# A gated cross-attention block on one core: Wq and Wk turned one by one, x of batch 0 held back, projections by column halves

## The diff under test

x of batch 0 is loaded only after Wq has landed; ctx of batch 1 goes ahead of it. Loads of x of the later batches and most stores go in pairs of tiles. Wq and Wk have a semaphore each, are turned one by one into two banks and copied one by one; the projections of batches 0 and 1 are issued in halves over the contracted columns, so each half needs only its half of the turned ctx. The orders of all five engines are rearranged; the parts up to about batch 1 are shown, and the rest is reordered in the same way. Work, products and numbers stay as they were; the two warm-up products between the weights and the projections go.

```diff
-        w_turn_bank = ffn_ps[0]
+        w_turn_bank = ffn_ps[0], ffn_ps[2]
 # SyncE: loads and stores
             def load_x(b, l):
+                if (b, l) == (0, 0):
+                    sp.wait_ge(wq_in, 16)
                 sp.dma_start(x_rows[:, b, l, :], x[b, l * P:(l + 1) * P, :]).then_inc(x_in[b][l], 16)
+            def load_x_pair(b, h):
+                sp.dma_start(x_rows[:, b, 2 * h:2 * h + 2, :], x[b, 2 * h * P:(2 * h + 2) * P, :].rearrange("(t p) n -> p t n", p=P))\
+                  .then_inc(x_in[b][2 * h], 16)
+            def store_pair(b, h):
+                sp.wait_ge(final_done, T * b + 2 * h + 2)
+                sp.dma_start(out[b, 2 * h * P:(2 * h + 2) * P, :].rearrange("(t p) n -> p t n", p=P), y_rows[b % 2][:, 2 * h:2 * h + 2, :])\
+                  .then_inc(stored[b][2 * h], 16)
             load_ctx(0)
+            load_ctx(1)
             load_x(0, 0)
             load_x(0, 1)
             load_x(0, 2)
+            load_weights()
             load_x(0, 3)
-            load_ctx(1)
             load_ctx(2)
-            load_weights()
             turn_x(0, 0)
             turn_x(0, 1)
-            load_x(1, 0)
-            load_x(1, 1)
+            load_x_pair(1, 0)
             turn_p(0, 0)
...
 # ScalarE
-            def copy_wqk():
-                act.wait_ge(w_turned, 1)
-                act.activation(wqk_full[:, :], w_turn_bank[:, :], ACT.Copy).then_inc(wqk_full_done, 1)
+            def copy_wqk(i):
+                c = slice(i * C, (i + 1) * C)
+                act.wait_ge(w_turned, i + 1)
+                act.activation(wqk_full[:, c], w_turn_bank[i][:, c], ACT.Copy).then_inc(wqk_full_done, 1)
...
-            act.dma_start(wqk_rows[:, 0:C], wq).then_inc(wqk_in, 16)
-            act.dma_start(wqk_rows[:, C:2 * C], wk).then_inc(wqk_in, 16)
+            act.dma_start(wqk_rows[:, 0:C], wq).then_inc(wq_in, 16)
+            act.dma_start(wqk_rows[:, C:2 * C], wk).then_inc(wk_in, 16)
...
+            copy_wqk(0)
             copy_ct(0, 0)
-            copy_wqk()
+            copy_wqk(1)
             weights_qk_hi()
+            copy_q(0, 0)
+            copy_ct(1, 0)
             x_hi(0, 0)
-            copy_q(0, 0)
...
 # VectorE, the start
             dve.memset(warm[:, :], 0.0).then_inc(warm_done, 1)
+            copy_ct2(0, 1)
+            weights_qk_lo()
             stats_x(0, 0)
             moments_x(0, 0)
-            copy_ct2(0, 1)
             stats_x(0, 1)
+            moments_x(0, 1)
+            copy_k(0, 1)
             stats_x(0, 2)
...
 # VectorE, the new order around the first ffn
+            p_lo(1, 1)
+            moments_y(0, 1)
+            z_lo(0, 0)
+            weights_lo(0)
+            p_lo(1, 2)
+            weights_lo(1)
+            weights_lo(2)
+            z_lo(0, 1)
+            weights_lo(3)
             x_lo(1, 0)
...
 # TensorE
             def project(b, i):
-                if b < FULL and i == 0:
-                    pe.wait_ge(ct_full_done, b + 1)
-                    pe.wait_ge(ct2_full_done, b + 1)
-                    pe.wait_ge(wqk_full_done, 1)
...
-                    if b < FULL:
-                        last = pe.matmul(qk_bank(b, i)[:, :], wqk_full[:, c], ct_full[:, b % 2, j, :], start=j == 0, stop=j == CT - 1)
-                        continue
...
+            def project_half(b, i, j):
+                pe.wait_ge(wqk_full_done, i + 1)
+                pe.wait_ge((ct_full_done, ct2_full_done)[j], b + 1)
+                c = slice((i * CT + j) * P, (i * CT + j + 1) * P)
+                product = pe.matmul(qk_bank(b, i)[:, :], wqk_full[:, c], ct_full[:, b % 2, j, :], start=j == 0, stop=j == CT - 1)
+                if j == CT - 1:
+                    product.then_inc(qk_done, 1)
...
-            def turn_weights_qk():
-                pe.wait_ge(wqk_in, 32)
-                for i in range(T):
-                    last = pe.transpose(w_turn_bank[:, i * P:(i + 1) * P], wqk_rows[:, i * P:(i + 1) * P], ident[:, :])
+            def turn_weights_qk(i):
+                pe.wait_ge((wq_in, wk_in)[i], 16)
+                for j in range(i * CT, (i + 1) * CT):
+                    last = pe.transpose(w_turn_bank[i][:, j * P:(j + 1) * P], wqk_rows[:, j * P:(j + 1) * P], ident[:, :])
                 last.then_inc(w_turned, 1)
...
-            keep_busy(10, pv_ps[0])
+            keep_busy(7, pv_ps[0])
             pe.wait_ge(ident_done, 2)
+            turn_weights_qk(0)
+            keep_busy(3, pv_ps[0])
             turn_ctx(0, 0)
             turn_ctx(0, 1)
-            turn_weights_qk()
-            keep_busy(2, pv_ps[0])
-            project(0, 0)
-            project(0, 1)
+            turn_weights_qk(1)
+            project_half(0, 0, 0)
+            project_half(0, 1, 0)
+            project_half(0, 0, 1)
+            project_half(0, 1, 1)
             turn_ctx(1, 0)
             turn_ctx(1, 1)
             energy(0, 0)
             energy(0, 1)
             energy(0, 2)
+            project_half(1, 0, 0)
             energy(0, 3)
+            project_half(1, 1, 0)
+            project_half(1, 0, 1)
+            project_half(1, 1, 1)
             turn_ctx(2, 0)
-            project(1, 0)
-            project(1, 1)
             turn_ctx(2, 1)
             energy(1, 0)
             energy(1, 1)
+            project(2, 0)
             energy(1, 2)
-            project(2, 0)
             project(2, 1)
             energy(1, 3)
             attend(0, 0)
+            energy(2, 0)
+            turn_weights_max()
             attend(0, 1)
-            turn_weights_max()
-            energy(2, 0)
+            attend(0, 2)
             energy(2, 1)
+            attend(0, 3)
             energy(2, 2)
-            attend(0, 2)
-            attend(0, 3)
             energy(2, 3)
+            ffn(0, 0)
+            ffn(0, 1)
             attend(1, 0)
+            attend(1, 1)
             turn_ctx(3, 0)
-            attend(1, 1)
             turn_ctx(3, 1)
-            ffn(0, 0)
+            ffn(0, 2)
+            attend(1, 2)
...
```

More of the change, by code:

```diff
@@ L214, in _ @@
             turn_p(0, 3)
-            load_x(1, 3)
-            load_x(2, 0)
+            load_x_pair(1, 1)
+            load_x_pair(2, 0)
             turn_x(0, 2)
-            load_x(2, 1)
-            load_x(2, 2)
+            load_x_pair(2, 1)
+            turn_p(1, 0)
             turn_x(0, 3)
-            load_x(2, 3)
-            turn_p(1, 0)
+            turn_p(1, 1)
+            turn_z(0, 0)
+            turn_p(1, 2)
+            turn_z(0, 1)
             turn_x(1, 0)
-            turn_p(1, 1)
-            turn_p(1, 2)
             turn_p(1, 3)
+            turn_x(1, 1)
             load_ctx(3)
[L228 to L233, removed]
+            turn_z(0, 2)
             turn_x(1, 2)
+            load_x_pair(3, 0)
             turn_p(2, 0)
+            load_x_pair(3, 1)
             turn_x(1, 3)
+            turn_z(0, 3)
             turn_p(2, 1)
-            turn_z(0, 2)
-            turn_z(0, 3)
+            turn_p(2, 2)
             turn_x(2, 0)
-            turn_p(2, 2)
             turn_p(2, 3)
-            store(0, 0)
             turn_x(2, 1)
-            load_x(3, 3)
+            store_pair(0, 0)
             turn_z(1, 0)
-            store(0, 1)
             turn_z(1, 1)
             turn_x(2, 2)
-            store(0, 2)
-            turn_x(2, 3)
+            store_pair(0, 1)
             turn_z(1, 2)
             turn_p(3, 0)
+            turn_x(2, 3)
             turn_z(1, 3)
-            turn_x(3, 0)
             turn_p(3, 1)
             turn_p(3, 2)
+            turn_z(2, 0)
+            turn_x(3, 0)
             turn_p(3, 3)
[L259 to L262, removed]
             turn_x(3, 1)
+            store_pair(1, 0)
+            turn_z(2, 1)
             turn_x(3, 2)
-            turn_z(2, 1)
-            store(1, 2)
-            store(1, 3)
+            store_pair(1, 1)
             turn_z(2, 2)
@@ L270, in _ @@
             turn_x(3, 3)
-            store(2, 0)
             turn_z(3, 0)
             turn_z(3, 1)
+            store_pair(2, 0)
             turn_z(3, 2)
-            store(2, 1)
-            store(2, 2)
-            store(2, 3)
             store(3, 0)
             store(3, 1)
+            store_pair(2, 1)
             store(3, 2)
             store_second_half(3, 3)
-            for b in range(B):
-                for l in range(T):
-                    sp.wait_ge(stored[b][l], 32 if (b, l) == (LAST, T - 1) else 16)
+            for b in range(LAST):
+                for h in range(2):
+                    sp.wait_ge(stored[b][2 * h], 16)
+            for l in range(T):
+                sp.wait_ge(stored[LAST][l], 32 if l == T - 1 else 16)
         @block.gpsimd
@@ L368, in _ @@
             mean_x(1, 0)
+            rstd_x(0, 3)
             mean_x(1, 1)
@@ L372, in _ @@
             norm_x(1, 0)
+            mean_x(1, 2)
+            rstd_y(0, 0)
+            norm_z(0, 0)
+            mean_x(1, 3)
+            rstd_y(0, 1)
+            norm_z(0, 1)
```

(352 more changed lines are left out.)

55 lines of the change are left out of this document (15 added, 40 removed).

## What the kernel has to compute

```python
# x (4,512,512), ctx (4,512,256), Wq, Wk (128,256), weight (512,512), all float32
q = einsum('bnc,dc->bnd', ctx, Wq) + bq
k = einsum('bnc,dc->bnd', ctx, Wk) + bk
attention = softmax(einsum('bnd,bmd->bnm', q, k), axis=-1)
y = x + tanh(g_xattn) * einsum('bln,bmn->blm', layernorm(x), attention)
o = einsum('bln,nk->blk', layernorm(y), weight) * scale
o = o * tanh(norm(o)) / (norm(o) + 1e-7)      # norm over the last axis, floored at 1e-7
o = o * min(0.99 / norm(o), 1)
out = y + tanh(g_ffn) * o
```

## Baseline

| | |
|---|---|
| median of 3 runs | 131.34 us (131.3 to 131.7) |
| the profiled execution | 130.24 us, its span 128.2 us |
| TensorE (PE) busy | 118.5 us, 92% of the span |
| VectorE (DVE) busy | 103.3 us, 81% |
| ScalarE (ACT) busy | 82.5 us, 64% |
| GpSimd (POOL) busy | 79.4 us, 62% |
| mean of one VectorE pass `y_bn` / `z_parts` | 681 ns / 748 ns |
| granted TensorE clock, mean | 0.988 of full speed |

### One profiled run, no edit

One profiled execution on the slowest core, in us unless ns is written; L12 is line 12 of the kernel. 1 busy time (PEld: TensorE's weight loads), 2 busy tenths in 40 slices (PEclk: granted clock), 3 DMA queues, 4 the chain that ended last, 5 costly groups with the idle time before them and its releaser, 6 DMA issues.

```text
span 128.2 us, 1986 instructions
## 1 busy us (share of the span) xinstructions
PE 118.5 (92%) x517; PEld 57.9 (45%) x517; DVE 103.3 (81%) x241; ACT 82.5 (64%) x206; POOL 79.4 (62%) x149
## 2 busy tenths in 40 slices
PE   6989998999999889999999999999999999999920
PEld 2444453564644445745544444444444444445400
DVE  0069889999999967997999799779999487491962
ACT  0453799899999958969968959917444323423330
POOL 2056879562059762689899789988876566215110
PEclk9999999999999999999999999999999999999995
DMA  2989999799999985898898969998996845772062
GB/s 55 337 235 376 337 229 228 155 211 167 278 229 208 242 245 88 124 199 167 152 212 213 236 151 196 130 240 203 278 175 202 154 92 128 151 215 84 16 229 82
DMA packets 58042, 24.51 MB, mean 191 GB/s; under 512 B 50864, under 2 KB 53424, under 8 KB 58032
## 3 DMA queue, kind: packets, MB, share of 16 engines
q1 hardware_dynamic: 57024, 23.99, 83.8%
q10 hardware_dynamic: 1008, 0.40, 1.4%
HBM read 7.87 MB, written 4.19 MB: 94 GB/s over the span
## 4 chain that ended last, share of the span: by engine, by line
PE 58%; DVE 14%; DMA 4%; ACT 4%; SPq 3%; issue 2%; POOL 1%; POOLq 0%; DVEq 0%
PE ffn_ps L1065 10%; PE ffn_ps L1067 10%; PE ffn_ps L1066 10%; PE pv_ps L1065 8%; PE pv_ps L1066 7%; PE pv_ps L1067 7%; DVE p_parts L746 5%; DMA xt<-x_parts 4%; SPq L181 3%; DVE neg_max L738 2%; DVE w_max L830 2%; ACT probs L475 2%; PE front_ps L1067 1%; PE front_ps L1065 1%; PE front_ps L1066 1%
## 5 line engine op out<-in xcount | busy, mean ns | idle before, releaser
L1065 PE MATMUL pv_ps<-pt,xt 128*128 128x512 f16 x64 | 24.3, 379 | 1.3 <-DMA pt<-p_parts 0.7
L1066 PE MATMUL pv_ps<-pt,xt 128*128 128x512 f16 x64 | 24.3, 379 | 0.0
L1067 PE MATMUL pv_ps<-pt,xt 128*128 128x512 f16 x64 | 24.3, 379 | 0.0
L1065 PE MATMUL ffn_ps<-w_hi,zt 128*128 128x512 f16 x60 | 22.8, 379 | 0.0
L1066 PE MATMUL ffn_ps<-w_hi,zt 128*128 128x512 f16 x60 | 22.7, 379 | 0.0
L1067 PE MATMUL ffn_ps<-w_lo,zt 128*128 128x512 f16 x60 | 22.7, 379 | 0.0
L527 ACT ACTIVATE wqk_full<-ffn_ps,f_unit 128x512 bf16<-128x512 f32 x15 | 10.2, 681 | 11.8 <-PE ffn_ps L1067 11.8
L520 ACT ACTIVATE z_parts<-zn 128x512 f16<-128x512 f32 x15 | 9.4, 626 | 12.9 <-POOL zn L342 12.9
L318 POOL TENSOR_SCALAR xn<-x_rows,x_nm,x_rstd 128x512 f32<-128x512 f32 x16 | 13.8, 861 | 4.6 <-DVE x_parts L759 3.9
L342 POOL TENSOR_SCALAR zn<-y_rows,y_nm,y_rstd 128x512 f32<-128x512 f32 x16 | 15.3, 954 | 1.7 <-issue 1.5
L785 DVE TENSOR_TENSOR z_parts<-zn,z_parts 128x512 f16<-128x512 f32 x15 | 11.1, 748 | 3.5 <-ACT z_parts L520 3.3
(11 more groups left out here) (130 smaller groups left out, 233.6 us busy)
## 6 DMA issues: line engine op xcount, KB each, us to landing
x_rows<-in_x SPq DMA_DIRECT2D x16, 256.0 KB, 4.8
out<-y_rows SPq DMA_DIRECT2D x15, 256.0 KB, 2.3
ctx_rows<-in_ctx SPq DMA_DIRECT2D x4, 512.0 KB, 6.7
ws_rows<-in_L_ffn_weight SPq DMA_DIRECT2D x1, 1024.0 KB, 11.5
scale_all<-in_L_ffn_scale SPq DMA_DIRECT2D x1, 256.0 KB, 11.6
xt<-x_parts SPq DMA_TRANSPOSE x16, 3.7
pt<-p_parts SPq DMA_TRANSPOSE x16, 3.2
zt<-z_parts SPq DMA_TRANSPOSE x15, 3.2
```

The source lines that it names most:

```text
L1065: pe.matmul(dst, lhs_hi, rhs_hi, start=start, stop=False)
L1066: pe.matmul(dst, lhs_lo, rhs_hi, start=False, stop=False)
L1067: return pe.matmul(dst, lhs_hi, rhs_lo, start=False, stop=stop)
```

## A guess before measuring

TensorE was taken as the bound: its work, earlier waits and a fixed tail. Of at most 2.9 us (1.0 us start, 1.9 us waits) about half, 1.4 us, should remain, giving 129.9 us, range 128.4 to 131.7 us.

## Measured

Slower: a run takes 2.4% more time than it did.

| | time | ratio to before, 95% interval |
|---|---|---|
| before, 4 runs | 131.38 us (131.3 to 131.7) | |
| changed, 4 runs | 134.88 us (134.22 to 136.34) | 1.0245 [1.0172, 1.0318] |
| changed, profiled again, 1 run | 133.78 us, span 131.7 us | |

The change made the kernel slower. The ratios leave out executions in a slower state, here the one of 136.34 us. Busy times in it: TensorE 119.1 us, VectorE 104.5 us, ScalarE 82.7 us, GpSimd 81.1 us, each within 2 us of before; what grew is idle time.

The account below looks back on a forecast made before the run.

Parts of the forecast that it names:

- Start of the projections: Front of TensorE: Wq turned before ctx, half of ctx enough; projections at about 7.1 us instead of 8.13, 1.0 us earlier.
- the late x: VectorE feeding transposes, 30 to 38 us: x of batch 0 comes later, VectorE starts no earlier, TensorE waits longer for it.
- a possible 2.9 us: Most that could be won on TensorE: 1.0 us from the earlier start and 1.9 us from later waits.
- the 1.5 us given up for all of it: Part of the 2.9 us not expected, as VectorE starts no earlier; about half, 1.4 us, was to remain.
- The waits that were to go: TensorE: 0.59 us ahead of batch 1's energies, 0.70 for turned probabilities, 0.60 for turned x; together 1.9 us.
- From 50 us on TensorE never stops: TensorE from 50 us: busy 10.00 us of 10.00 and 20.00 of 20.00, so only earlier start and waits can change.
- The way to slower that was named: At ffn(0, 0), now ahead of attend(1, 0): weights_lo and z_lo late, a 3.9 us wait giving 132.3 us; slower 0.16.

Follow-up runs that it names:

- The front of the change alone: Kernel before with Wq and Wk turned one by one, projections by halves, start orders changed, x loaded at once, ctx of batch 1 after it: 132.17 us, 1.0108.
- both edits: Changed kernel without the wait for Wq and with k copied ahead of the statistics of x: 135.50 us, 1.0314 of before.

## Looking back

### Why the prediction was wrong

A gain of 1.4 us, to 129.9 us, was forecast; the kernel became slower, 134.88 us against 131.38 us (ratio 1.0245 [1.0172, 1.0318]).

**The main cause** is the wait that loads x of batch 0 only when Wq has landed. VectorE then stood idle for 2.07 us until it could read x at 11.23 us (6.54 us before); the copy of k stood behind x in its queue, and TensorE's first energies, which need k, started at 13.74 us. With that wait alone taken out they started at 11.72 us and the kernel took 132.08 us, 1.0075 [1.0044, 1.0105] of before. The wait costs 1.85 us between two profiled executions, and 1.7% by the two ratios, about 2.2 us. Put alone into the kernel before, it cost 1.9% (ratio 1.0187 [1.0109, 1.0264]), a part of which may be a fallen clock: in its profiled execution six records of energies took 4.19 us instead of 2.81 us. The wait also holds back the loads that stand behind x in SyncE's queue (ctx of batch 2 was issued at 9.04 us instead of 5.47 us), but up to 50 us the changed kernel's trace lists no wait of VectorE or of TensorE's products for any of these.

The Trainium skill, PSUM — Partial Sum Buffer, section Engine vs sequencer instructions, says that VectorE's queue is strictly first in, first out; the trace agrees, with the copy of k at 12.85 us behind work on x although its product was ready at 11.15 us.

**Start of the projections, 1.0 us earlier expected: right in kind.** It was 0.65 us earlier (7.48 against 8.13 us), and 1.02 us (7.11 us) without the wait for Wq, as forecast.

**The step that failed: the late x was noted, then priced only as slower feeding of the transposes.** The forecast said that VectorE would start no earlier than before and that half of a possible 2.9 us would be lost. In fact VectorE first read x 4.69 us later than before, and the wait for Wq alone cost about 2.2 us, more than the 1.5 us given up for all of it. The forecast never followed VectorE's new order from the late x to the copy of k, on which the first energies wait. The earlier projections were worth less than nothing there: they were 0.65 us ahead, and the energies 0.48 us behind (13.74 against 13.26 us).

**VectorE's idle time early on is the price, not the place where TensorE waits.** VectorE is full from 21.84 to 38 us (15.98 of 16.16 us), so 2 us lost before that come back as waits of TensorE somewhere. Copying k first, with x still late, started the first energies at 12.24 us and gave a wait of 4.07 us before the energies of batch 1: 135.74 us. The same order with x there in time left VectorE idle for 2.03 us ahead of k, and took 135.50 us, although 132.08 us was reached with the statistics of x first.

The sizes follow this closely as far as the energies of batch 1, which in all these traces start 0.83 us after VectorE begins its copy of k of batch 1. From its first copy of ctx to that copy VectorE took 13.08 us without the wait, 15.25 us in the changed kernel, and 16.13 and 16.12 us with k first (x late and x in time). Its listed idle time in that stretch was 1.01, 2.67, 3.46 and 3.45 us: measured from the kernel without the wait, the added idle time makes up some 0.8 of what the stretch grew by. Beyond that point the argument is less firm, because in the two traces with k first TensorE's clock fell as well, so that not all of their 135.74 and 135.50 us comes of VectorE.

**The waits that were to go, 1.9 us, grew.** TensorE's waits from the first energies on sum to 5.38 us after the change; 1.71 us of it lie ahead of the first energies, 1.54 us ahead of those of batch 1, both for a copy of k by VectorE, and 1.26 us ahead of a product with a turned x. The last isn't the wait's doing: with the wait for Wq taken out it was 1.38 us.

**"From 50 us on TensorE never stops", on which the sum was built: no longer true after the change.** It was busy for 9.76 us of 10 from 50 to 60 us and for 19.56 of 20 from 60 to 80 us, with waits of 0.24 us at 51.03 us and 0.44 us at 65.61 us. A sum that takes the stretch behind the change as fixed holds only if the order there stays; it was rearranged too.

**The way to slower that was named, a wait ahead of the first `ffn`, didn't happen:** in the changed kernel's trace no wait is listed there, where 3.9 us had been allowed for some nine VectorE passes moved ahead of it. That figure was not worked out from the nine passes of 0.7 us, which are 6.3 us. The time it gave, 132.3 us, was nearer than the forecast, but by a mechanism that did not occur.

**What stays open.** Without the wait for Wq the kernel is still 0.75% above before, though its energies of batch 1 start at 20.72 us, 1.12 us earlier than before (21.84 us). Its trace shows a wait of 1.38 us for a turned x at 39.10 us, in the new order of the middle; no run undid that order alone, so it isn't shown to be the cause. The front of the change alone, in the kernel before with x loaded ahead of ctx of batch 1, gained nothing (1.0108 [1.0038, 1.0178]): it waited 1.63 us for that ctx. Loads and stores in pairs weren't tried by themselves.

### What to carry to other kernels

When a load is held back, walk down the in-order queue of every engine that reads it and look at what stands behind that read; an engine that is full later pays for each early idle microsecond. A wait that is removed by reordering that engine may only move, as here, if the engine gets its work no earlier: look at whether its idle time shrank, not at whether the named wait went. An earlier start of the busiest engine is worth only what its second input, here ctx of batch 1 or k, lets through.

### What the runs showed of the hardware

Holding the load back delayed x by more than the hold. x was issued at 4.08 us instead of 1.78 us, 2.30 us later, and landed 7.1 us after that instead of 6.4 us, so about 3.0 us later; between its issue and its landing the DMA engines ran empty. Busy share of the 16 DMA engines in tenths, 4 to 14 us in 40 slices, of the changed kernel and then without the wait:

```profile
DMA  9999999995210003466767779999999999999999
```

```profile
DMA  9999999999999999644834458899999999999999
```

With the wait the share is zero from about 7.0 to 7.75 us, which begins 2.9 us after x was issued, and SyncE took 2.25 us to issue the weights behind it; without the wait the share never fell below 0.3 in this stretch and that issue took 0.50 us. With the wait alone in the kernel before, where only ctx of batch 0 goes ahead of x, x was issued at 4.55 us and landed 4.7 us later; so the order of the loads may have a part in the 7.1 us, and no run separates the two. The Trainium skill, DMA: Bandwidth & Descriptors, section Anatomy of one DMA — SWDGE (gpsimd) path, says that a semaphore wait is served by the issuing sequencer ahead of dispatch and that the DMA engines only consume their queues; the trace agrees for this load, which SyncE issued after waiting 2.3 us for Wq. Why the engines stood empty with x already issued isn't shown.

TensorE's granted clock fell in some executions after a long wait: in the first profile of the changed kernel (waiting 2.83 us for k, then a mean of 0.80), with k copied first (4.07 us, 0.79), with both edits (4.06 us, 0.58), and with the wait alone in the kernel before (2.26 us, 0.82). It didn't fall after every such wait: the last of these executions had waited 2.69 us ahead of its projections, and its clock was 1.00 from 8.13 to 21.84 us. What decides isn't shown. The stretches of the first profile and of both edits:

```profile
13.26:21.84 8.58, 7.56 (x14) 3.36 (x15) 7.38 (x16) 5.01 (x14) 7.24 (x13) 0.80 0.60 178
```

```profile
21.84:30.00 8.16, 6.40 (x13) 3.63 (x13) 8.06 (x13) 4.97 (x14) 4.75 (x7) 0.58 0.83 187
```

The means of 0.80 and 0.58 mix the levels of 2.4 and 1.2 GHz. In the first of them six records of energies took 4.32 us, against 2.81 us at full clock: that wait cost some 1.5 us more than its own length.
